# Three matmuls without a use at the end of TensorE's slot 0, in a cross-attention and mixture-of-experts kernel

## The chip, the cores and the metric

The kernel runs on one core of a Trainium2 chip (trn2). The metric is the device time of one execution in microseconds (us). A core has five engines that run their own instruction streams and meet at semaphores: TensorE (PE; its weight loads are shown apart as PEld), VectorE (DVE), ScalarE (ACT), GpSimd (POOL) and SyncE (SP), which here only issues DMAs. TensorE's clock is granted by the chip: a stretch shown with clock 1.00 runs at 2.4 GHz, one shown with 0.50 at 1.2 GHz.

## The reference

2048 tokens of width 256 go through a cross attention over 512 keys with 16 heads of 16, and then through a layer of 8 experts with one expert per token. Cut to what matters:

```python
x = x + xattn(layernorm(x), ctx, ...)
#   q, k, v quantised per head; attn = softmax(q k^T) quantised to 255 levels; out = (attn @ v) @ Wp + bp
x = x + ffn(layernorm(x), ...)
#   idx = argmax(x @ router^T)
#   for e in experts:  g = bitlinear(x, wg[e]); u = bitlinear(x, wu[e])
#                      y = bitlinear(square(relu(g)) * u, wd[e]); out += where(idx == e, y, 0)
```

`bitlinear` rounds its input per token to whole numbers up to 127 and its weights to -1, 0 or 1 times a scale.

## The kernel before

The 2048 tokens are 16 tiles of 128. Every engine runs the same function `tile_work(t)` for t = 0 to 15, with its own body: the first four tiles are unrolled, tiles 4 to 11 are a loop with two turns of four tiles, the last four are unrolled again. Each `tile_work` has eight slots (`u` = 0 to 7), one for each pair of heads, and the order in a slot is written out by hand. Around the pairs of the tile `t` the slots also carry the later stages of earlier tiles: `back1` is tile t-1 (projection, second norm, routing), `ffn1` is t-2 (mask, gate and up products), `ffn2` is t-3 (rounding of the hidden values), `ffn3` is t-4 (down products, result).

For a pair of heads the path is: TensorE's `score` (L1436, two matmuls 48x512 at once, into one of two score buffers), VectorE's maximum `s_max` (L994), GpSimd's bias `nb` (L792, L796), ScalarE's exponential `probs` (L638, two instructions), a DMA transpose (L469), and TensorE's `values` (L1457). `score(t, u + 2)` waits until the exponentials of two pairs earlier have read its buffer. So slot 0 of tile t scores pair 2, slot 1 scores pair 3, and so on; slots 6 and 7 score pairs 0 and 1 of the next tile.

In TensorE's slot 0 stand, in this order: the scores of pair 2, the values of pair 6 of the tile before, `spread_mask(ffn1)` (L1553, eight transposes, waiting for VectorE's `mask` L1177), and the second half of the queries of the next tile (L1410). Slot 1 begins with the scores of pair 3, then the values of pair 7 and 12 of the 16 down products of `ffn3` (`down`, L1575). The down products write the first half of the PSUM bank `ffn`; the gate and up products (L1524) write all of it in slots 3 to 6. VectorE reads it for `h` (L1213) in slot 7, and ScalarE reads the down result for `y_part` (L608) in slot 2. `down(ffn3, 0)` waits for `h` of tile t-3 by `h_done`.

`fill(count)` (L1585) is already there: it issues matmuls of ones by ones, 128x512, into `ffn`. It is called 80 times in all in the set-up and in the first tiles, up to 95.4 us. `L343` and `L372` are lines of the wait helper and the loop's registers.

Of the kernel before, what the change touches and what calls it, by code (L numbers as in the profile page):

```python
# [19 lines left out]
def cross_attention_moe(nc, x, ctx_t, wq, wkv, wp, biases, router, w_experts, out):  # L20
# [39 lines left out]
    with ctx:  # L60
# [9 lines left out]
        def signal(name, per_tile=1):  # L70
            return Signal(sem(name), per_tile)
# [228 lines left out]
        h_done = signal("h_done")  # L300
# [15 lines left out]
        y_part_done = signal("y_part_done")  # L316
# [6 lines left out]
        def shift(tile, by):  # L323
            return tile[0], tile[1] + by

        def number(tile):

            return tile[1] if tile[0] is None else None

        def exists(tile):  # L330

            return tile[0] is not None or 0 <= tile[1] < TILES
# [5 lines left out]
        def after(eng, what, tile, nth=None):  # L338


            if not exists(tile):
                return
            eng.wait_ge(what.sem, what.value(tile, what.per_tile if nth is None else nth))  # L343
# [39 lines left out]
        def is_last(t):  # L383

            return number(t) == TILES - 1
# [1003 lines left out]
        def _(pe):  # L1389
            def add_bias(to, which):  # L1390

                nc.tensor.matmul(to, ones_b[:, 0:P], bias3[:, which * D:(which + 1) * D], start=True, stop=False)
# [13 lines left out]
            def queries(t, c):  # L1406
                if c == 0:
                    after(pe, lnT1_done, t)
                    add_bias(front[:, 0:D], 0)
                ins = nc.tensor.matmul(front[:, 0:D], lnT1[:, c, :], wq_sb[:, c, :], start=False, stop=(c == DC - 1))  # L1410
                if c == DC - 1:
                    ins.then_inc(q_psum.sem, 1)
# [12 lines left out]
            def score(t, pair):  # L1425

                t, pair = unit(t, pair)
                if not exists(t):
                    return
                if pair == 0:  # L1430
                    after(pe, qT_done, t)
                before, b_pair = unit(t, pair - 2)
                for j in range(2):
                    after(pe, exp_done, before, 2 * b_pair + j + 1)
                    r = slice(j * SLOT, j * SLOT + ROWS)
                    last = nc.tensor.matmul(scores[pair % 2][:, j, :], qT[r, parity(t), pair, :],  # L1436
                                            kT[r, pair, :], start=True, stop=True)
                last.then_inc(scores_done.sem, 1)
# [102 lines left out]
            def route(t):  # L1541

                if number(t) == 0:
                    pe.wait_ge(got_router, 16)
                after(pe, lnT2_done, t)
                product(back[:, 0:EXPERTS], lambda c: lnT2[:, c, :], lambda c: rT[:, c, :]) \
                    .then_inc(logits_psum.sem, 1)
# [9 lines left out]
            def down(t, part):  # L1557
                if part == 0:

                    if number(t) == 0:  # L1560
                        pe.wait_ge(w_ready, 3 * EXPERTS)
                    if number(t) in (TILES - 4, TILES - 1):
                        after(pe, exp_done, LAST)
                    elif number(t) == TILES - 3:
                        after(pe, h_done, t)
                    elif number(t) == TILES - 2:
                        after(pe, y_part_done, shift(t, -2))
                    else:
                        after(pe, h_done, shift(t, 1))
                each = DC * EXPERTS // FFN_PARTS  # L1570
                if part * each % EXPERTS == 0:
                    after(pe, hm_done, t, part * each // EXPERTS + 1)
                for i in range(part * each, (part + 1) * each):
                    c, e = i // EXPERTS, i % EXPERTS
                    last = nc.tensor.matmul(result_bank(t), masked_hidden(t)[:, c, e, :], dn_w[:, c, e, :],  # L1575
                                            start=(i == 0), stop=(i == DC * EXPERTS - 1))
                if part == FFN_PARTS - 1:
                    last.then_inc(y_psum.sem, 1)
# [3 lines left out]
            def fill(count):  # L1582

                for i in range(count):
                    nc.tensor.matmul(ffn[:, :], ones_b[:, 0:P], ones_b[:, :], start=True, stop=True)  # L1585
# [9 lines left out]
            def turn_attention(t):  # L1595
                if number(t) != TILES - 1:
                    after(pe, maskT_done, shift(t, -1))
                turn_norm(t, back, attn, attn_done, attnT_psum)

            def turn_first_norm(t):  # L1600
                after(pe, qT_done, shift(t, -1))
                turn_norm(t, front, ln1, ln1_done, lnT1_psum)
# [4 lines left out]
            def turn_last_probs(j):  # L1607

                if j == 0:
                    pe.wait_ge(idents_ready, 3)  # L1610
                after(pe, exp_done, LAST, HEADS - 1 + j)
                for k in range(KC):
                    last = nc.tensor.transpose(probs_bank(j)[:, k, :], probs[:, RING - 1, j, k * P:(k + 1) * P],
                                               ident_h[:, :])
                last.then_inc(last_probs_psum, 1)
# [7 lines left out]
            def tile_work(t):  # L1623
                ahead, ahead2, ahead3 = shift(t, 1), shift(t, 2), shift(t, 3)
                back1, ffn1, ffn2, ffn3 = shift(t, -1), shift(t, -2), shift(t, -3), shift(t, -4)
                for u in range(PAIRS):
                    if is_last(t) and u == 7:
                        turn_last_probs(0)
                        route(NEXT_LAST)
                    score(t, u + 2)  # L1630
                    if u == 2:
                        if exists(ffn3):
                            down(ffn3, 3)
                        if exists(back1):
                            turn_attention(back1)
                    if u == 6:
                        if exists(ffn1):
                            gate_up(ffn1, 3)
                    values(t, u - LAG)
                    if u == 0:  # L1640
                        if exists(ffn1):
                            spread_mask(ffn1)
                        if exists(ahead):
                            if number(t) == 0:
                                queries(ahead, 0)
                            queries(ahead, 1)
                    if u == 1:
                        if exists(ffn3):
                            down(ffn3, 0)
                            down(ffn3, 1)  # L1650
                            down(ffn3, 2)
                    if u == 3:
                        if exists(back1):
                            projection(back1)
                        if exists(ffn1):
                            gate_up(ffn1, 0)
                    if u == 4:
                        if exists(ahead):
                            turn_queries(ahead)
                        if exists(ffn1):  # L1660
                            gate_up(ffn1, 1)
                    if u == 5:
                        if exists(ffn1):
                            gate_up(ffn1, 2)
                        if exists(ahead2):
                            turn_first_norm(ahead2)
                    if u == 6:
                        if exists(back1):
                            turn_second_norm(back1)
                    if u == 7:  # L1670
                        if exists(back1) and not is_last(t):
                            route(back1)
                        if exists(ahead2):
                            queries(ahead2, 0)
                    if t[0] is None and 8 * t[1] + u < len(FILL):
                        fill_slot(8 * t[1] + u)
                    if t[0] is None and 8 * t[1] + u == W_FROM - 1:

                        pe.wait_ge(w_abs_ready, 3 * ABS_SPLIT)
                        pe.wait_ge(w_abs_ready_dve, 3 * (EXPERTS - ABS_SPLIT))  # L1680
                        nc.tensor.matmul(ffn[:, 0:3 * EXPERTS], ones[:, :],
                                         w_abs[:, :, :].rearrange("p m e -> p (m e)"),
                                         start=True, stop=True).then_inc(w_sum_psum, 1)
# [87 lines left out]
```

## Time and profile before

| | us |
|---|---|
| median of three runs | 362.33 |
| lowest and highest of them | 361.01 and 363.94 |
| the profiled execution, its own time | 358.91 |
| its span, from the first to the last instruction | 357.1 |
| time outside its span | 1.8 |
| mean granted clock of TensorE in the span | 0.947 |

The profiled execution is 3.4 us (0.9%) shorter than the median. Durations are read from it.

### The profile page before, as it was taken

The numbers are of one execution on the slowest core, as the hardware profiler recorded it, in microseconds if no ns is written. First come the engines' busy times: TensorE is split into PE (matmuls) and PEld (weight loads), VectorE is DVE, ScalarE is ACT, GpSimd is POOL, SyncE is SP. The second block draws the span as 40 slices with busy tenths as digits, with TensorE's granted clock in tenths as the row PEclk, the third lists the DMA queues.
The fourth block names the chain that finished last, engine by engine and source line by source line (L and its number), as shares of the span: only waits on it lengthen the run. The fifth ranks groups of instructions, "written<-read, shape, count | busy, mean of one in ns | idle before, by whom it ended". The sixth has DMA issues, their size and how long they took to land.

```text
span 357.1 us, 9163 instructions
## 1 busy us (share of the span) xinstructions
PE 320.4 (90%) x2556; PEld 179.3 (50%) x2580; DVE 317.3 (89%) x714; ACT 290.6 (81%) x699; POOL 165.0 (46%) x503
## 2 busy tenths in 40 slices
PE   8988799888889989999899999999998999898884
PEld 3643345444446455555455555556454546465543
DVE  7797889899999999999899999997999999888654
ACT  1589897879898999989898989897989899887321
POOL 6312325977744445354534445453544444434441
PEclk9999589999998999899989999987989999989989
DMA  7995466776776968779877776765789878876001
GB/s 262 395 322 96 90 111 129 125 133 121 144 124 131 150 134 157 140 136 143 137 141 142 140 153 139 155 132 118 154 125 165 130 150 122 150 133 128 7 17 44
DMA packets 154389, 50.21 MB, mean 141 GB/s; under 512 B 144814, under 2 KB 151982, under 8 KB 154352
## 3 DMA queue, kind: packets, MB, share of 16 engines
q1 hardware_dynamic: 152448, 45.06, 65.9%
q10 hardware_dynamic: 1904, 4.72, 3.6%
q8 instruction: 16, 0.26, 0.3%
q14 instruction: 21, 0.17, 0.1%
HBM read 12.20 MB, written 2.10 MB: 40 GB/s over the span
## 4 chain that ended last, share of the span: by engine, by line
PE 29%; DVE 26%; issue 13%; ACT 12%; SPq 8%; POOL 5%; DMA 5%; ACTq 0%; POOLq 0%; DVEq 0%
DVE s_max L994 14%; ACT probs L638 8%; SPq L469 5%; DMA probsT<-probs 5%; PE scores L1436 4%; PE ffn L1575 3%; PE heads_out L1457 2%; PE scores L1524 2%; PE back L1536 2%; PE scores L1475 2%; PE ffn L1524 2%; PE front L1410 1%; PE scores L1575 1%; SPq L485 1%; POOL nb L796 1%
## 5 line engine op out<-in xcount | busy, mean ns | idle before, releaser
L638 ACT ACTIVATE probs<-scores,nb,q_scale 128x512 uint8<-128x512 f32 x256 | 197.3, 779 | 27.5 <-POOL nb L796 25.3
L994 DVE TENSOR_REDUCE s_max<-scores 128x2 f32<-128x1024 f32 x128 | 155.8, 1217 | 16.0 <-PE scores L1436 15.4
L792 POOL TENSOR_TENSOR nb<-s_max,q_nscale 128x2 f32<-128x2 f32 x128 | 25.5, 200 | 136.7 <-DVE s_max L994 118.4
L1436 PE MATMUL scores<-kT,qT 48*128 48x512 bf16 x256 | 74.4, 404 | 9.9 <-ACT probs L638 7.1
L1524 PE MATMUL ffn<-gu_w,am 128*128 128x512 bf16 x210 | 54.5, 380 | 4.3 <-DVE am L1196 3.6
L1457 PEld LDWEIGHTS heads_out<-V,probsT 128*128 128x128 f16 x1024 | 36.9, 97 | 31.0 <-issue 20.5
L1436 PEld LDWEIGHTS scores<-kT,qT 48*128 48x128 bf16 x256 | 18.4, 93 | 67.2 <-ACT probs L638 45.8
L638 ACT ACTIVATION_READ_ACCUMULATOR probs<-scores,nb,q_scale 128x1 f32 x256 | 51.3, 200 | 0.0
L1457 PE MATMUL heads_out<-V,probsT 128*128 128x16 f16 x1024 | 45.8, 171 | 3.2 <-DMA probsT<-probs 3.2
L796 POOL TENSOR_TENSOR nb<-nb,ln_levels 128x2 f32<-128x2 f32 x128 | 31.3, 245 | 10.0
L1524 PEld LDWEIGHTS ffn<-gu_w,am 128*128 128x128 bf16 x224 | 19.1, 97 | 22.8 <-DVE am L1196 4.2
L1575 PE MATMUL ffn<-dn_w,hm 128*128 128x256 bf16 x192 | 29.4, 305 | 0.0
L1585 PE MATMUL ffn<-ones_b 128*128 128x512 bf16 x72 | 21.8, 413 | 0.8 <-issue 0.5
L1575 PEld LDWEIGHTS ffn<-dn_w,hm 128*128 128x128 bf16 x192 | 19.0, 109 | 6.7 <-issue 2.9
L1410 PE MATMUL front<-wq_sb,lnT 128*128 128x256 f32 x64 | 22.1, 436 | 0.0
L1196 DVE TENSOR_TENSOR am<-maskT,aT 128x1024 bf16<-128x1024 bf16 x32 | 21.0, 661 | 1.1 <-ACT maskT L582 1.1
L766 POOL TENSOR_TENSOR rstd<-var,minus_half 128x1 f32<-128x1 f32 x32 | 17.8, 556 | 2.5
L1196 DVE TENSOR_TENSOR hm<-maskT,hT 128x1024 bf16<-128x1024 bf16 x26 | 17.9, 687 | 0.0
L582 ACT ACTIVATE qT<-front 128x1024 bf16<-128x1024 bf16 x16 | 16.4, 1028 | 0.6 <-PE front L1420 0.2
L1536 PE MATMUL back<-wp_sb,attnT 128*128 128x256 f32 x64 | 16.4, 379 | 0.0
L857 POOL TENSOR_TENSOR y<-y_part,x 128x256 f32<-128x256 f32 x15 | 12.4, 830 | 7.2 <-ACT y_part L608 7.1
L1397 PE MATMUL back<-rT,lnT 128*128 128x8 f32 x64 | 9.8, 261 | 5.5 <-ACT lnT L582 5.2
(181 smaller groups left out, 536.0 us busy)
## 6 DMA issues: line engine op xcount, KB each, us to landing
w_raw<-in_w_experts ACTq DMA_DIRECT2D x5, 768.0 KB, 13.3
w_raw<-in_w_experts SPq DMA_DIRECT2D x3, 768.0 KB, 13.3
x_ln<-in_x SPq DMA_DIRECT2D x16, 128.0 KB, 2.4
x_res<-in_x SPq DMA_DIRECT2D x16, 128.0 KB, 2.3
out_x<-y SPq DMA_DIRECT2D x16, 128.0 KB, 1.9
probsT<-probs SPq DMA_TRANSPOSE x127, 3.1
ctxT<-in_ctx_t ACTq DMA_DIRECT2D x1, 512.0 KB, 3.5
wkv_sb<-in_wkv SPq DMA_DIRECT2D x2, 256.0 KB, 7.1
```

The costliest lines, as they stand in the source:

```text
L638: nc.scalar.activation(low[:, j, :, 0], scores[i][:, j, :], ACT.Exp, bias=nb[:, i, j:j + 1], scale=q_scale[:, parity(t), hd:hd + 1], accum ...
L792: nc.gpsimd.tensor_tensor(nb0[:, i, :], s_max[:, i, :], q_nscale[:, parity(t), 2 * pair:2 * pair + 2], ALU.mult) \
L796: nc.gpsimd.tensor_tensor(nb[:, i, :], nb0[:, i, :], ln_levels[:, :], ALU.add) \
L994: nc.vector.tensor_reduce(s_max[:, pair % 2, :], scores[pair % 2][:, :, :], axis=AX.X, op=ALU.max) \
L1196: nc.vector.tensor_tensor(to[:, c, :, :], maskT[:, tile_slot(t, 4), :, :], src[:, c, :].unsqueeze(1).broadcast_to([P, EXPERTS, P]), ALU.mu ...
L1410: ins = nc.tensor.matmul(front[:, 0:D], lnT1[:, c, :], wq_sb[:, c, :], start=False, stop=(c == DC - 1))
L1436: last = nc.tensor.matmul(scores[pair % 2][:, j, :], qT[r, parity(t), pair, :], kT[r, pair, :], start=True, stop=True)
L1457: last = nc.tensor.matmul(heads_out[:, hd * HD:(hd + 1) * HD], probsT[:, pair % RING, j * KC + k, :], V[:, k, hd * HD:(hd + 1) * HD], star ...
L1524: last = nc.tensor.matmul(gate_bank(t), am[:, c, e, :], gu_w[:, c, e, :, :].rearrange("p a n -> p (a n)"), start=(i == 0), stop=(i == DC * ...
L1536: nc.tensor.matmul(back[:, 0:D], attnT[:, c, :], wp_sb[:, c, :], start=False, stop=False)
L1575: last = nc.tensor.matmul(result_bank(t), masked_hidden(t)[:, c, e, :], dn_w[:, c, e, :], start=(i == 0), stop=(i == DC * EXPERTS - 1))
L1585: nc.tensor.matmul(ffn[:, :], ones_b[:, 0:P], ones_b[:, :], start=True, stop=True)
```

## The change

In every tile that has down products (t = 4 to 15) TensorE now issues three matmuls without a use at the end of slot 0, after the queries. As they write the bank `ffn`, two waits stand before them: for `h` of tile t-3, which reads that bank, and for `y_part` of tile t-5, which reads the down result of the tile before.

```diff
@@ tile_work of TensorE, u == 0
                             if number(t) == 0:
                                 queries(ahead, 0)
                             queries(ahead, 1)
+                        if exists(ffn3):
+                            after(pe, h_done, ffn2)
+                            after(pe, y_part_done, shift(ffn3, -1))
+                            fill(3)
                     if u == 1:
                         if exists(ffn3):
                             down(ffn3, 0)
```

## Rows read from the trace of the kernel before

**Rows 1.** The page's first part and its clock by slices
```profile
PE 320.4 (90%) x2556; PEld 179.3 (50%) x2580; DVE 317.3 (89%) x714; ACT 290.6 (81%) x699; POOL 165.0 (46%) x503
...
PEclk9999589999998999899989999987989999989989
```

**Rows 2.** Windows of whole tiles: us, busy by engine, clock, DMA, GB/s
```profile
108.80:127.66 18.86, 17.82 (x156) 10.37 (x153) 17.84 (x40) 16.94 (x42) 8.56 (x30) 0.91 0.79 140
...
202.52:220.69 18.17, 16.79 (x154) 9.69 (x151) 17.32 (x40) 16.73 (x42) 8.58 (x30) 1.00 0.71 144
...
238.88:258.53 19.65, 18.77 (x157) 10.76 (x154) 17.53 (x40) 16.92 (x42) 8.65 (x30) 0.84 0.66 133
258.53:277.19 18.66, 17.59 (x154) 10.20 (x152) 17.93 (x40) 16.96 (x42) 8.67 (x30) 0.91 0.86 143
```

**Rows 3.** Windows at the clock's first and last fall after set-up, and inside two stretches
```profile
108.60:108.80 0.20, 0.20 (x9) 0.20 (x9) 0.20 (x2) 0.20 (x1) 0.20 (x1) 0.92 0.91 189
340.80:341.00 0.20, 0.20 (x6) 0.14 (x3) 0.20 (x3) 0.00 (x0) 0.00 (x0) 0.69 0.00 0
...
108.80:112.00 3.20, 3.20 (x28) 1.99 (x25) 2.89 (x6) 3.18 (x8) 1.28 (x4) 0.50 0.58 126
...
238.60:245.20 6.60, 6.60 (x46) 3.89 (x46) 5.08 (x12) 5.48 (x13) 2.20 (x7) 0.50 0.59 119
```

**Rows 4.** Timeline, TensorE, tile 10 at clock 1.00: start, us, instruction
```profile
220.69 0.62 PE L1553 MATMUL back<-ident_b,mask 128*128 128x128 bf16 x8
221.15 0.65 PE L1410 MATMUL front<-wq_sb,lnT 128*128 128x256 f32 x2
221.74 0.43 PE L1436 MATMUL scores<-kT,qT 48*128 48x512 bf16 x2
...
223.71 0.89 PE L1436 MATMUL scores<-kT,qT 48*128 48x512 bf16 x2
...
226.43 0.39 PE L1436 MATMUL scores<-kT,qT 48*128 48x512 bf16 x1 [0.37 <-ACT probs L638]
```

**Rows 5.** Timeline, VectorE, the same tile
```profile
219.42 0.41 DVE L1213 TENSOR_TENSOR h<-g_square,ffn 128x256 f32<-128x256 f32 x1
...
222.86 1.21 DVE L994 TENSOR_REDUCE s_max<-scores 128x2 f32<-128x1024 f32 x1
...
225.08 1.21 DVE L994 TENSOR_REDUCE s_max<-scores 128x2 f32<-128x1024 f32 x1
```

**Rows 6.** Timeline, TensorE, tile 4 with a stretch at the low clock
```profile
108.80 1.04 PE L1553 MATMUL back<-ident_b,mask 128*128 128x128 bf16 x8
...
110.73 0.61 PE L1436 MATMUL scores<-kT,qT 48*128 48x512 bf16 x2
```

**Rows 7.** Timeline, VectorE: tile 4
```profile
111.38 1.23 DVE L994 TENSOR_REDUCE s_max<-scores 128x2 f32<-128x1024 f32 x1 [0.24 <-PE scores L1436]
...
113.65 1.22 DVE L994 TENSOR_REDUCE s_max<-scores 128x2 f32<-128x1024 f32 x1
```

**Rows 8.** Timeline, VectorE: tile 6, pair 4; tile 7, pair 6; tile 8, pair 6
```profile
150.79 1.23 DVE L994 TENSOR_REDUCE s_max<-scores 128x2 f32<-128x1024 f32 x1 [0.36 <-PE scores L1436]
...
173.94 1.23 DVE L994 TENSOR_REDUCE s_max<-scores 128x2 f32<-128x1024 f32 x1 [0.73 <-PE scores L1436]
...
193.34 1.23 DVE L994 TENSOR_REDUCE s_max<-scores 128x2 f32<-128x1024 f32 x1 [0.35 <-PE scores L1436]
```

**Rows 9.** Fills that are there: the line, and groups of three
```profile
L1585 PE MATMUL ffn<-ones_b x72: 376/379/634, 24.1 to 95.4; 128*128 128x512 bf16 x72
...
43.41 1.49 PE L1585 MATMUL ffn<-ones_b 128*128 128x512 bf16 x3
...
47.97 0.81 PE L1585 MATMUL ffn<-ones_b 128*128 128x512 bf16 x3
```

**Rows 10.** Who waited for whom, 100 to 335 us: total, times, longest
```profile
DVE s_max L994 <- PE scores L1436: 10.1, 18, 1.5
...
PE heads_out L1457 <- DMA probsT<-probs: 3.2, 6, 1.2
```

**Rows 11.** Timeline, ScalarE: tile 10, the result read in slot 2
```profile
226.53 0.48 ACT L608 ACTIVATE y_part<-ffn,y_scale 128x256 f32<-128x256 f32 x1
```

## The prediction

> **What bounds the kernel now.** The page's first part comes first: TensorE is busy 90% of the span, VectorE 89%, ScalarE 81% [rows 1]. No engine has a fifth of its time free, and the shares don't tell whether three more matmuls per tile fit in. The clock line shows that TensorE runs at the full clock nearly everywhere, with dips [rows 1]. Reading the clock in 0.2 us steps over the whole span gives where the dips lie: after the set-up there are seven stretches at 0.50 (1.2 GHz), all others are at 1.00. They begin at 108.7, 146.3, 183.9, 238.5, 258.9, 313.5 and 340.9 us; six last some 3.4 us and one, at 238.5, lasts 6.8 [rows 3], where the first and the last of the seven falls stand, and the inside of the first stretch and of the long one. The last is behind tile 15's slots, so six fall in tiles that the change touches: 4, 6, 8, 11, 12 and 15.
>
> The windows cut at the start of `spread_mask` give the price of a dip. A tile without one takes 18.17 us; I looked at five more, four at 18.05 to 18.23 and one (tile 7) at 19.20 with a DMA transpose that came 1.2 us late [rows 2, 10]. A tile with a dip takes 18.86 or 18.66, the one with the long dip 19.65 [rows 2]. A dip costs 0.5 to 0.7 us, the long one 1.5; all six together 0.7 + 0.6 + 0.5 + 1.5 + 0.5, and 0.5 taken for tile 15, some 4.3 us. In a dip of 3.4 us TensorE does 1.7 us less work, so two thirds of that loss are taken up by slack, and it is then worth asking where the slack is.
>
> In a tile at full clock VectorE and ScalarE lead. The scores of pair 3 start at 221.74 and end at 222.17, and `s_max` takes them up at 222.86: 0.69 us of slack [rows 4, 5]. TensorE waits again inside the scores of pair 4 (0.89 us for two matmuls that take 0.39 side by side, so 0.5 idle) and for 0.37 in the scores of pair 5, both for ScalarE [rows 4]. In a tile with a dip it is the other way: the scores of pair 3 end at 111.34 and `s_max` starts at 111.38, having waited 0.24 us for them [rows 6, 7]. There TensorE is the bound from the transposes on.
>
> **The change part by part.** Nothing is removed, and no DMA or other queue is moved. Two waits and three matmuls are added in 12 tiles, 36 matmuls.
>
> The duration of one. A lone fill is shown with 379 ns at the full clock, three with 0.81: (0.81 - 0.379) / 2 = 0.216 us for each that follows. At the low clock 634 ns and 1.49: 0.428 each [rows 9]. So three fills hold TensorE for 0.65 us, or for 1.28 in a dip. Queued behind them on TensorE are the scores of pair 3, the values of pair 7, and the down products.
>
> The waits. `h` of tile t-3 ends at 219.83, the fills' place in tile 10 is at 221.7 [rows 4, 5]; `y_part` of tile t-5 ended a tile less a slot earlier, as that of this tile is read in slot 2 at 226.53 [rows 11]. Both are over, and the first is one that `down` makes anyway a slot later. I take nothing for their arrival. Issuing them costs TensorE's sequencer something that no row shows by itself: the scores start without an idle time behind the queries [rows 4], so it runs ahead there. I take 0.05 us for each tile, between 0 and 0.2.
>
> A tile at the full clock. The scores of pair 3 end 0.65 later, at 222.82, against 222.86: just hidden. The scores of pair 4 start at 224.36 for 223.71 and, with both halves ready, end at 224.79 for 224.60, against `s_max` at 225.08: hidden. TensorE is then 0.2 behind, and the 0.37 us at pair 5 take that up. So such a tile pays the 0.05. The cover is thin: with none of it, it would pay 0.65. Six tiles: 0.3 us, from 0 to 3.9.
>
> A tile with a short dip. Tile 4: `s_max` of pair 3 moves from 111.38 to 112.66. VectorE's own work until the next `s_max` takes 113.65 - 111.38 = 2.27 us without a gap [rows 7], so pair 4 moves by the same 1.28. TensorE itself is at that point only 0.65 behind, since what the fills push out of the dip runs at the full clock, if the dip lasts as long as now. Further down VectorE has idle time ahead of pair 6, where it waits for TensorE; 0.35 us of that stands in tile 8 and 0.73 in tile 7 [rows 8], so the 1.28 shrinks to about 0.9. Tile 6 gets there by another way: `s_max` of pair 4 already waited 0.36 us for the scores [rows 8], which leaves 1.28 - 0.36 = 0.9. So 0.86 us for each of tiles 4, 6, 8 and 12, and 0.65 for tile 15, which has no queries in slot 0 and more slack: 4.1 us, from 0 (the slack takes it up, as it took two thirds of the dip) to 5 x 1.28 = 6.4.
>
> The tile with the long dip, 11. The clock stayed low there for a second 3.4 us. With 1.28 us more of matmuls in the first part, it may well rise after the first 3.4. That gives back up to 1.5 - 0.6 = 0.9 and costs the 0.86 of a short dip. I take 0, from -0.9 to 1.3.
>
> Do the fills prevent dips? All six dips begin between 0.5 us before and 0.4 us after the start of a `spread_mask`. The fills stand 1.0 us behind that start [rows 4], so a dip that comes is there before them, and the nearest fills ahead of it are those of the tile before, some 17 us earlier. What TensorE does in slots 6 and 7, just ahead of a dip, isn't changed. The Trainium skill, TensorE: Matmul & The Clock Gate, section "What's actually happening", says that the throttled state is the default and activity releases it, which speaks for the change. By that rule the fills ought to raise the clock; where they stand the trace gives them only the release of the long dip.
>
> Sum: 0.3 + 4.1 + 0 = 4.4 us. On the profiled execution 358.91 + 4.4 = 363.3. The runs' median is 3.4 us above that execution, which I can't put down to a row, so I add the same 4.4 to it: 362.33 + 4.4 = 366.7, 1.2% slower. All ends low is -0.9, all high 11.6.
>
> **The rivals.** (a) The fills are hidden, in the dips too. For it: of the 1.7 us that TensorE loses in a dip only 0.6 come out in the tile. Against it: that slack is used up by the dip, as `s_max` then waits for the scores in tiles 4 and 6 [rows 7, 8]. It would give 0 to 1.5 us more, some 363.0.
>
> (b) The dips go: faster. The mechanism is the clock in slot 0 and around it, at tiles 4, 6, 8, 11, 12, 15. If the fills keep the clock at 1.00 there, the 4.3 us come back and each tile pays only the 0.05: 4.3 - 0.6 = 3.7 us less, 358.6, or 355.2 for the profiled execution. It decides for faster as soon as more than half of the dips are gone. Against it is the order in time above; for it, that a tile's timing moves a little with the fills, and so where dips fall is not fixed. The rule of the Trainium skill named above is the one that makes this outcome.
>
> (c) The cover in the full-clock tiles isn't there. The slack at pair 3 is 0.69 against 0.65, and any issue time tips it over; also the longer tiles with dips may lead to more dips. With 0.65 in six tiles and two dips more (at 0.6 + 0.86 each): 3.9 + 4.1 + 2.9 = 10.9 at the far end, half of that in the middle beyond the forecast: some 8, that is 370.3.
>
> (d) A wait that holds TensorE: `h` is ready 1.9 us before the fills, so it would need VectorE to fall back by as much. That is no case of weight.
>
> **How the numbers follow.** A measurement of this kernel can tell about 1% from no change, 3.6 us. The forecast (365.0 to 368.5) has a chance of 0.45, (a) 0.29, (b) 0.12, (c) 0.14. The forecast's slim lower end lies inside 1%, with 0.04. So slower by over 1% is 0.41 + 0.14 = 0.55, within 1% is 0.29 + 0.04 = 0.33, faster by over 1% is 0.12. The range leaves out (b), and the far half of (c): from 361.5, the low end of (a), to 371.0.
>
> **What the profile after should show.** 36 fills at L1585 beyond 100 us, between L1410 and the scores of pair 3, with 0.81 us for three at the full clock and up to 1.5 in a dip. In full-clock tiles `s_max` of pair 3 starts without a wait, or one under 0.1, and a tile takes 18.1 to 18.3 us. In tiles with a dip the wait of `s_max` for the scores of pair 3 grows from 0.24 to about 1.5, the tile takes 19.4 to 19.8, and the total of VectorE's waits for scores rises from 10.1 us [rows 10] to about 15. Dips begin where they do now, close to a `spread_mask`, five to seven of them, none over 3.5 us long. The prediction is wrong if the dips become fewer (b), if tiles with dips stay at 18.8 (a), or if full-clock tiles take 18.7 or more (c).

## The result, and the profile after

| | before | changed |
|---|---|---|
| median of six executions each, us | 361.86 | 366.61 |
| lowest to highest | 360.65 to 363.94 | 365.34 to 370.06 |
| ratio, 95% interval | | 1.0154, 1.0111 to 1.0197 |
| profiled execution, its own time | 358.91 | 366.56 |
| its span, mean granted clock | 357.1, 0.947 | 364.8, 0.935 |

The kernel became 4.75 us slower by the medians, 1.5% by the ratio. Here and below a ratio is formed from the executions within 1.5% of the fastest of the same kernel on that chip, while a median is that of all executions. The profiled pair differs by more, 7.65 us, as the profiled execution of before lay 3 us under its median.

The first lines of the changed kernel's page, to be read against [rows 1]. All engines have done the same work but TensorE, and VectorE's share has fallen from 89 to 86%: it waits more.
```profile
PE 326.3 (89%) x2580; PEld 182.2 (50%) x2616; DVE 313.7 (86%) x714; ACT 290.2 (80%) x699; POOL 164.3 (45%) x503
...
L1585 PE MATMUL ffn<-ones_b 128*128 128x512 bf16 x96 | 32.9, 449 | 2.5 <-issue 1.8
...
L1585 PEld LDWEIGHTS ffn<-ones_b 128*128 128x128 bf16 x116 | 12.1, 112 | 11.8 <-issue 5.8
```
The weight loads of the fills are 116 for 80 before, so all 36 ran. Of their matmuls only two of three have a record (96 for 72); where a group of three is shown as two with an idle time "issue" ahead, the first stood there.

Who waited for whom in the changed kernel, 100 to 345 us, against [rows 10]:
```profile
DVE s_max L994 <- PE scores L1436: 17.2, 19, 1.5
```
VectorE's waits for scores have grown by 7 us, from 10.1 us in 18 waits to 17.2 in 19. Few waits, each longer: a cost that sits in some tiles. How much of the 7 us is owed to the fills one pair can't tell: second profiles, which follow below, show 13.1 us in 19 waits without the fills and 16.4 in 20 with them.

Windows of five whole tiles of the changed kernel, 8 to 12, with the columns of [rows 2]:
```profile
187.69:207.22 19.53, 18.21 (x155) 10.29 (x154) 17.70 (x40) 16.85 (x42) 8.57 (x30) 0.91 0.66 136
207.22:225.39 18.17, 16.92 (x156) 9.86 (x155) 17.32 (x40) 16.71 (x42) 8.54 (x30) 1.00 0.70 144
225.39:245.00 19.61, 18.24 (x155) 10.37 (x154) 17.41 (x40) 16.70 (x42) 8.59 (x30) 0.91 0.66 134
245.00:263.17 18.17, 16.91 (x156) 9.88 (x155) 17.33 (x40) 16.71 (x42) 8.60 (x30) 1.00 0.71 144
263.17:282.87 19.70, 18.44 (x155) 10.62 (x155) 17.87 (x40) 16.84 (x42) 8.63 (x30) 0.91 0.78 136
```
The clock column sorts these tiles. At clock 1.00 a tile takes 18.17 us with its three fills, to the hundredth what it took without them [rows 2]. With a dip (clock 0.91) it takes 19.5 to 19.7, where it took 18.7 to 18.9.

The timeline of TensorE in tile 10, which has a dip, against [rows 6]:
```profile
225.39 0.77 PE L1553 MATMUL back<-ident_b,mask 128*128 128x128 bf16 x8
225.96 1.16 PE L1410 MATMUL front<-wq_sb,lnT 128*128 128x256 f32 x2
227.34 1.06 PE L1585 MATMUL ffn<-ones_b 128*128 128x512 bf16 x2 [0.22 <-issue]
228.33 0.61 PE L1436 MATMUL scores<-kT,qT 48*128 48x512 bf16 x2
```
and VectorE in the same tile, against [rows 7]:
```profile
228.98 1.22 DVE L994 TENSOR_REDUCE s_max<-scores 128x2 f32<-128x1024 f32 x1 [1.36 <-PE scores L1436]
...
235.88 1.23 DVE L994 TENSOR_REDUCE s_max<-scores 128x2 f32<-128x1024 f32 x1 [0.48 <-PE scores L1436]
```
The queries are shown up to 227.12; a matmul behind them starts 0.06 us ahead of their shown end [rows 4], so at 227.06, and the scores start at 228.33: 1.27 us for three fills at the low clock, for which 1.28 was worked out. VectorE has nothing to do in that time and stands for 1.36 us at pair 3. The second line is pair 6 of the same tile.

In tile 9, at the full clock, the maximum of pair 3 has no wait at all:
```profile
208.38 0.59 PE L1585 MATMUL ffn<-ones_b 128*128 128x512 bf16 x2
208.91 0.39 PE L1436 MATMUL scores<-kT,qT 48*128 48x512 bf16 x2
...
209.38 1.21 DVE L994 TENSOR_REDUCE s_max<-scores 128x2 f32<-128x1024 f32 x1
```

The 7.7 us between the two spans divide so. Tile 4's `spread_mask` starts 1.14 us later (109.94 for 108.80), ahead of the first of the new fills: chance between executions. Tiles 4 to 14 take 210.57 us for 204.50, 6.07 more; tile 15 takes 17.48 for 17.10; what is left, under 0.1 us, lies behind it. Within tiles 4 to 14, seven have a dip and take 19.64 in the mean, four have none; in the profile of before five had one, six none. No dip is longer than 3.5 us.

### The profile page after: what moved, and what is told of

Its sections match the earlier page's. It is cut to its first block, busy times and chain, and to the rows that moved or that the text cites. A ratio compares the mean times of both kernels' runs of the same rounds, so it can differ in the third digit from the quotient of the medians.

```text
span 364.8 us, 9235 instructions
## 1 busy us (share of the span) xinstructions
PE 326.3 (89%) x2580; PEld 182.2 (50%) x2616; DVE 313.7 (86%) x714; ACT 290.2 (80%) x699; POOL 164.3 (45%) x503
## 4 chain that ended last, share of the span: by engine, by line
PE 35%; DVE 28%; issue 12%; ACT 12%; POOL 5%; SPq 3%; DMA 2%; POOLq 0%; ACTq 0%; DVEq 0%
DVE s_max L994 16%; ACT probs L638 8%; PE scores L1436 5%; PE ffn L1585 3%; PE front L1410 3%; PE back L1536 3%; PE ffn L1524 2%; PE heads_out L1457 2%; DMA probsT<-probs 2%; PE scores L1524 2%; PE back L1553 2%; SPq L469 2%; POOL nb L796 2%; PE back L1397 2%; PE back L1538 1%
## 5 line engine op out<-in xcount | busy, mean ns | idle before, releaser
L1436 PE MATMUL scores<-kT,qT 48*128 48x512 bf16 x256 | 71.2, 405 | 10.1 <-ACT probs L638 7.0
L1436 PEld LDWEIGHTS scores<-kT,qT 48*128 48x128 bf16 x256 | 17.0, 93 | 68.2 <-ACT probs L638 49.1
L1585 PE MATMUL ffn<-ones_b 128*128 128x512 bf16 x96 | 32.9, 449 | 2.5 <-issue 1.8
L1524 PEld LDWEIGHTS ffn<-gu_w,am 128*128 128x128 bf16 x224 | 19.1, 98 | 24.3 <-DVE am L1196 5.9
L1575 PE MATMUL ffn<-dn_w,hm 128*128 128x256 bf16 x192 | 26.2, 281 | 0.0
L1410 PE MATMUL front<-wq_sb,lnT 128*128 128x256 f32 x64 | 24.4, 475 | 0.0
L1575 PEld LDWEIGHTS ffn<-dn_w,hm 128*128 128x128 bf16 x192 | 17.4, 100 | 5.0 <-issue 2.7
L1585 PEld LDWEIGHTS ffn<-ones_b 128*128 128x128 bf16 x116 | 12.1, 112 | 11.8 <-issue 5.8
L1536 PE MATMUL back<-wp_sb,attnT 128*128 128x256 f32 x64 | 16.4, 379 | 0.0
```

Of the source, the lines that this page charges most:

```text
L1524: last = nc.tensor.matmul(gate_bank(t), am[:, c, e, :], gu_w[:, c, e, :, :].rearrange("p a n -> p (a n)"), start=(i == 0), stop=(i == DC * ...
L1536: nc.tensor.matmul(back[:, 0:D], attnT[:, c, :], wp_sb[:, c, :], start=False, stop=False)
```

## The experiments

All ratios are to the kernel before, run beside it on the same chip. The mean granted clock of each execution is a measure of its dips: 3.4 us at the low clock are 0.005 of it.

**The kernel before, a second profile.** No edit.

> The kernel before, unchanged, for a second profile. All theories: tiles without a stretch at the low clock take 18.0 to 18.3 us, tiles with a short one 18.6 to 18.9. The count of such stretches in tiles 4 to 15 is asked for: 5 to 7 if the 6 of the first profile are typical; 8, as in the changed kernel's profile, if that count is chance from execution to execution and not owed to the change. One open point of the forecast hangs on it: a stretch of 6.8 us is seen again in the kernel before or not.

363.89 us, one execution. Five dips in tiles 4 to 14 and one in tile 15, and one of them long. One of the five isn't near a `spread_mask` but in the middle of tile 7, 7.6 us behind it, just after TensorE had waited 0.75 us for a late transpose; that tile takes 20.67 us. Tiles 10 and 11, and the inside of the long dip (tile 8's end into tile 9):
```profile
206.20:212.60 6.40, 6.40 (x44) 3.66 (x43) 5.26 (x13) 5.29 (x13) 2.51 (x10) 0.50 0.64 129
226.64:245.24 18.60, 17.67 (x150) 10.31 (x152) 17.42 (x40) 16.82 (x42) 8.59 (x30) 0.91 0.70 140
245.24:263.41 18.17, 16.80 (x154) 9.66 (x152) 17.33 (x40) 16.72 (x42) 8.60 (x30) 1.00 0.71 144
```
Tile 10 without the fills, in a short dip, takes 18.60; with them it takes 19.61 above. This is the cleanest pair: the fills cost 1.0 us in that tile. Pairs 3 and 6 of VectorE in it:
```profile
229.22 1.23 DVE L994 TENSOR_REDUCE s_max<-scores 128x2 f32<-128x1024 f32 x1 [0.34 <-PE scores L1436]
...
236.12 1.23 DVE L994 TENSOR_REDUCE s_max<-scores 128x2 f32<-128x1024 f32 x1 [0.48 <-PE scores L1436]
```
The wait at pair 3 grew from 0.34 to 1.36 us, 1.02 more, and the tile by 1.01. The wait at pair 6 is 0.48 in both: it gives nothing back.

**The waits alone.**

```diff
                         if exists(ffn3):
                             after(pe, h_done, ffn2)
                             after(pe, y_part_done, shift(ffn3, -1))
-                            fill(3)
```

> The two waits of the change without the three matmuls. Theory (the cost is TensorE's time ahead of the scores of pair 3): no change from before, 0.997 to 1.003, full-clock tiles at 18.0 to 18.3 us. Rival (the cost is issuing or waiting at that place): 1.005 to 1.015, and VectorE waits longer for scores in tiles at the full clock too.

362.16 us, ratio 0.9984 (0.9893 to 1.0076). Tiles 9 and 10, at the full clock, take 18.16 us. Neither the arrival nor the issue of the waits costs anything that can be seen in them; the time as a whole is known only within 0.9%. Its profile has seven dips in tiles 4 to 14, two of them long, and yet its time is that of before. So five to seven dips are what an execution without fills has by chance.

**The same fills one step later.**

```diff
-                        if exists(ffn3):
-                            after(pe, h_done, ffn2)
-                            after(pe, y_part_done, shift(ffn3, -1))
-                            fill(3)
                     if u == 1:
                         if exists(ffn3):
+                            after(pe, h_done, ffn2)
+                            after(pe, y_part_done, shift(ffn3, -1))
+                            fill(3)
                             down(ffn3, 0)
```

> The same waits and three matmuls, moved from the end of slot 0 to slot 1 behind the scores of pair 3 and the values of pair 7, just ahead of the down products. Theory (in a dip the scores of pair 3 come 1.28 us late and VectorE waits): the maximum of pair 3 is again no more than 0.3 us late, only the scores of pair 4 are up to 0.65 us late, a tile with a dip takes 19.1 to 19.4 us for 19.5 to 19.8, and the ratio to before is 1.004 to 1.010. Rival (what counts is TensorE's time in the tile, wherever it stands): 1.012 to 1.018 as in the changed kernel, dip tiles 19.5 to 19.8. Rival (what counts is the number of dips): as many dips as the changed kernel's 8, and the ratio follows them.

The four executions took 364.27, 366.48, 379.28 and 379.83 us. The ratio of 1.0091 (0.9978 to 1.0204) is of the first two only; the other two are another thing than what was expected. The profiled one is among them, with a mean clock of 0.883. Tiles 9 and 10 of it, and the inside of a dip:
```profile
209.43:229.89 20.46, 19.45 (x158) 11.17 (x158) 17.68 (x40) 16.87 (x42) 8.52 (x30) 0.83 0.65 128
229.89:250.37 20.48, 19.46 (x159) 11.17 (x159) 17.69 (x40) 16.90 (x43) 8.60 (x30) 0.83 0.63 128
...
229.20:235.80 6.60, 6.37 (x41) 3.69 (x43) 5.16 (x13) 5.63 (x13) 2.45 (x9) 0.50 0.60 124
```
From tile 6 on each tile has a long dip, ten in a row, each beginning 0.4 to 1.0 us ahead of a `spread_mask`, and tiles 6 to 14 take 20.3 to 20.7 us. The other long execution has the same mean clock, 0.882; the two short ones have 0.934 and 0.944, and none of these three was profiled. Earlier in the same execution tile 4, with a short dip, took 19.09 us, where 19.1 to 19.4 was expected and the changed kernel has 19.71: moved behind the scores, the fills delay them no more (`s_max` of pair 3 waits 0.24 us, as before), and the tile is 0.6 shorter. That is one tile; the time as a whole can't tell, since the order of the tiles against the dips outweighs it. The third theory, that the number of dips rules, fits the profiled execution in kind: it has eleven, ten of them long, for the eight expected.

**Two fills ahead of where the dips begin.** In slot 7, into the bank `front`, which is free there.

```diff
                     if u == 7:
+                        if exists(shift(t, -3)) and exists(ahead2):
+                            after(pe, lnT1_done, ahead2)
+                            for i in range(2):
+                                nc.tensor.matmul(front[:, :], ones_b[:, 0:P], ones_b[:, :], start=True, stop=True)
                         if exists(back1) and not is_last(t):
                             route(back1)
```

> No fills in slot 0. Two matmuls 128x512 of ones into the free bank front instead, in slot 7 of tiles 3 to 13, between the values and the routing, where TensorE waits some 0.3 us for ScalarE and just ahead of where the dips begin. Theory (the fills of the change came too late in the tile to prevent a dip, ones ahead of it can): fewer dips in tiles 4 to 14, 0 to 3 for 5, and a ratio of 0.988 to 0.997. Rival (dips don't depend on such matmuls at all): 5 or 6 dips, and a ratio of 0.999 to 1.004, as the two are mostly hidden in the wait.

Four executions, 355.90 to 367.34 us, median 362.39 against 362.50; too wide for a ratio. But the profile (361.62 us) shows no dip in tiles 4 to 14. Its tiles 8 and 10:
```profile
187.58:206.23 18.65, 17.42 (x152) 9.68 (x154) 17.62 (x40) 16.89 (x42) 8.59 (x30) 1.00 0.70 140
224.39:242.56 18.17, 17.05 (x154) 9.71 (x154) 17.32 (x40) 16.73 (x42) 8.59 (x30) 1.00 0.72 144
```
A dip can be prevented, then, by matmuls at the right place. Could it be the delay that they cause, and not their work? TensorE just ahead of tile 10, first with them, then without, in the first profile of before:
```profile
222.02 0.38 PE L1674 MATMUL front<-ones_b 128*128 128x512 bf16 x1
222.26 0.61 PE L1397 MATMUL back<-rT,lnT 128*128 128x8 f32 x4
...
218.56 0.61 PE L1397 MATMUL back<-rT,lnT 128*128 128x8 f32 x4 [0.32 <-ACT lnT L582]
```
(One of the two fills has a record.) The routing behind them, L1397, starts 2.13 us ahead of `spread_mask` with them (224.39) and 2.13 without (220.69 [rows 4]): the fills stand wholly in a wait of TensorE for ScalarE and delay nothing here. What differs is that TensorE works in that wait.

**The same with more rounds.** No edit.

> The two matmuls in slot 7 alone, repeated with more rounds, as the first time its executions lay between 355.9 and 367.3 us. Theory (they prevent most dips, and late DMA transposes made the spread): mean granted clock of 0.955 to 0.98 in all executions against 0.93 to 0.957 of before, no or one dip in tiles 4 to 14, ratio 0.985 to 0.998. Rival (without dips nothing is won): 0.998 to 1.005 with the higher clock.

361.69 us, ratio 0.9983 (0.9945 to 1.0020), mean clock 0.964 over twelve executions against 0.941 over 23 of before. The clock is what the theory expected, the time is the rival's: nothing that can be told from no gain. The profile has two dips in tiles 4 to 14, both in the middle of a tile (tiles 4 and 5, which take 20.02 and 21.03 us). Such a tile isn't owed to the fills of slot 7: the second profile of before has one (20.67), and so have those of the waits alone (tile 5, 20.78) and of one fill in slot 0 (tile 5, 21.41). Two rows say where the gain isn't. Tile 8 takes 18.65 us without a dip (above, and 18.64 here) and took 18.67 with one, so there the dip had cost nothing. And TensorE waits longer for late transposes, here:
```profile
PE heads_out L1457 <- DMA probsT<-probs: 5.2, 7, 1.5
```
against 3.2 in 6 waits in both profiles of before [rows 10], and 0.9 and 3.3 in the two of the changed kernel. The four other profiles with fills in slot 7 have 5.0, 4.9, 5.1 and 1.6. That these waits are owed to the missing dips isn't shown.

**The change and the fills of slot 7 together.** Both edits.

> The change (three matmuls in slot 0) together with the two in slot 7 that left tiles 4 to 14 without a dip. Theory (the change costs only in dips; at the full clock its fills are hidden): few or no dips, full-clock tiles at 18.1 to 18.3 us with the fills of slot 0 in them, and the ratio to before is that of the slot-7 fills alone, 0.98 to 1.002. Rival (the fills cost at the full clock too): 1.008 or more.

360.84 us, ratio 0.9941 (0.9901 to 0.9982), mean clock 0.967. This is the changed kernel with two more matmuls in most tiles, and it is 2% faster than the changed kernel on the same chip (ratios 0.9941 and 1.0157). Its tile 10:
```profile
225.43:243.59 18.16, 17.20 (x157) 9.92 (x156) 17.32 (x40) 16.71 (x42) 8.59 (x30) 1.00 0.72 145
```
and what VectorE does in it:
```profile
225.29 1.21 DVE L994 TENSOR_REDUCE s_max<-scores 128x2 f32<-128x1024 f32 x1
227.59 1.21 DVE L994 TENSOR_REDUCE s_max<-scores 128x2 f32<-128x1024 f32 x1
```
No wait, 18.16 us, with five matmuls without a use in the tile. With the dips gone the change costs nothing that can be seen. It is the only kernel whose interval lies below 1, but the medians of all executions, 360.84 and 361.83, are only 0.3% apart, and its interval overlaps that of the slot-7 fills alone (0.9945 to 1.0020). That the fills of slot 0 win something beside those of slot 7 isn't shown.

**The changed kernel, a second profile and more times.** No edit.

> The changed kernel, unchanged, for a second profile and more times. Ratio 1.010 to 1.020 again. Theory (the fills make the low clock rise after 3.4 us where it stayed low for 6.8): no stretch of 6.8 us in tiles 4 to 15, while profiles of kernels without the fills have shown one, one and two. Rival (chance): a long stretch here too. Full-clock tiles at 18.0 to 18.3 us, tiles with a short dip 19.5 to 19.8.

367.61 us for 361.83, ratio 1.0157 (1.0095 to 1.0219). Five dips in tiles 4 to 14, in a time as long as the first profile's with seven. None is long. Tiles 10 and 12:
```profile
225.73:245.25 19.52, 18.11 (x158) 10.57 (x157) 17.44 (x40) 16.77 (x42) 8.55 (x30) 0.93 0.66 134
...
264.80:283.27 18.47, 17.14 (x155) 9.89 (x155) 18.02 (x40) 16.83 (x42) 8.65 (x30) 1.00 0.79 145
```
Tile 12 without a dip takes 18.47 us with its fills; with a dip it had taken 18.66 before [rows 2]. Tiles 4, 8 and 12, where a turn of the loop begins or the loop ends, are longer than 18.17 with no dip at all (19.13, 18.65 and 18.47 here), and so is tile 6 (18.40 in the second profile of before, 18.64 in the first of the changed kernel).

**Six fills in slot 0.** `fill(3)` becomes `fill(6)`.

> Six matmuls for three in slot 0. Theory (0.69 us of cover at the full clock, which three fills of 0.216 us just use up): the maxima of pair 3 now wait 0.5 to 0.7 us for the scores at the full clock, and such a tile takes 18.5 to 18.9 us for 18.17; a tile with a dip 20.0 to 21.2. Ratio 1.030 to 1.050. Rival (at the full clock there is much more cover than that): full-clock tiles stay at 18.1 to 18.3 us, ratio 1.018 to 1.028.

381.09 us, ratio 1.0518 (1.0451 to 1.0584), just over the 1.030 to 1.050 expected. Every one of the twelve tiles has a short dip, and tiles 4 to 14 take 20.35 to 20.52 us, so it says nothing of the full clock. Its tile 10:
```profile
231.93:252.40 20.47, 19.06 (x158) 11.02 (x158) 17.42 (x40) 16.84 (x42) 8.64 (x30) 0.92 0.63 128
```

**Six fills in slot 0 with the two of slot 7.** To see the cover at the full clock.

> Six matmuls in slot 0 and the two in slot 7. With six alone every tile had a dip, so that kernel showed nothing of the cover at the full clock; with the slot-7 fills most tiles should be free of dips. Theory (cover of 0.69 us at pair 3, of which six fills overrun 0.6 us): full-clock tiles 18.5 to 18.9 us, and VectorE waits about 0.6 us for the scores of pair 3 in each. Rival (the delay is given back later in the tile): the wait is there, but the tile stays at 18.1 to 18.3 us. Ratio 1.01 to 1.03 by the first, 0.99 to 1.00 by the second.

364.87 us, ratio 1.0086 (1.0040 to 1.0133), a little under the 1.01 to 1.03 expected. No dip in tiles 4 to 14. Tiles 9 and 10:
```profile
203.36:222.15 18.79, 17.86 (x162) 10.22 (x160) 17.42 (x40) 16.71 (x42) 8.54 (x30) 1.00 0.69 139
222.15:240.94 18.79, 17.85 (x161) 10.22 (x160) 17.41 (x40) 16.72 (x42) 8.60 (x30) 1.00 0.70 139
```
and VectorE in tile 10:
```profile
224.91 1.22 DVE L994 TENSOR_REDUCE s_max<-scores 128x2 f32<-128x1024 f32 x1 [0.53 <-PE scores L1436]
```
Six fills of 0.216 are 1.30 us; less the cover of 0.69 read from [rows 4, 5] that leaves 0.61; the tile is 18.79 - 18.17 = 0.62 longer. The cover is what it was read as, three fills just fit into it, and what goes past it is not given back.

**One fill in slot 0.** `fill(3)` becomes `fill(1)`.

> One matmul for three in slot 0. Theory (in a dip the delay of the scores of pair 3 goes into the tile nearly whole, at the full clock it is hidden): a tile with a short dip takes 18.9 to 19.3 us (0.43 us on top of 18.7), full-clock tiles 18.0 to 18.2 us, ratio 1.003 to 1.008. Rival (the cost comes in once the slack is gone, so it is not proportional): dip tiles stay at 18.6 to 18.8 us and the ratio is 0.998 to 1.002.

362.62 us, ratio 0.9967 (0.9922 to 1.0011). Six dips in tiles 4 to 14, none long. Tiles 9 and 10:
```profile
206.24:224.42 18.18, 16.76 (x155) 9.75 (x153) 17.33 (x40) 16.74 (x42) 8.59 (x30) 1.00 0.72 144
224.42:243.25 18.83, 17.59 (x154) 10.29 (x153) 17.51 (x40) 16.70 (x42) 8.63 (x30) 0.91 0.69 139
```
In the tile the expected cost is there, at the low end and below it: 18.83 for 18.60 in tile 10, 19.10 in tile 8 for 18.67 before. In the ratio it isn't: 1.003 to 1.008 was expected and lies outside the interval. Its mean clock is 0.946, that of the executions of before on that chip 0.935, so it had less time at the low clock; that one fill already ends the long dips would do that, but isn't shown by one profile.

**Three fills in slot 7 for two.** Nothing in slot 0.

> Three matmuls for two in slot 7, nothing in slot 0. Theory (two are enough to keep the clock up, what is left of dips in tiles 4 to 14 comes from tiles that a late DMA transpose held up): the same mean clock of 0.955 to 0.98, tiles 0 to 0.2 us longer, ratio 0.996 to 1.005. Rival (more fills keep the clock up more): clock 0.97 to 0.985 and a ratio of 0.985 to 0.995.

362.83 us, ratio 0.9973 (0.9934 to 1.0011), mean clock 0.959 against 0.935 of before on that chip: no better than two, which had 0.964 against 0.941.

The five profiles with fills in slot 7 settle what those do. In tiles 4 to 14, 55 in all, not one dip begins near a `spread_mask` (from 1.2 us ahead of it to 1.4 behind); the four that there are begin 6.5 to 12.1 us behind it. In the eight profiles without them 53 of 88 such tiles have a dip there. Tile 15 is the check within each kernel, as the fills stand only in slot 7 of tiles 3 to 13 and none stands ahead of it: it has its dip near the `spread_mask` in all thirteen profiles.

What the fills of slot 0 cost in one tile, from the windows of each profile:

| fills in slot 0 | tile at the full clock, us | tile 10 with a short dip, us | wait of `s_max` at pair 3 in it, us |
|---|---|---|---|
| 0 | 18.17 | 18.60 | 0.34 |
| 1 | 18.18 | 18.83 | 0.56 |
| 3 | 18.17 | 19.61, 19.52 | 1.36, 1.23 |
| 6 | 18.79 | 20.47 | 2.20 |

In each row the tile with the dip takes 18.17 us, the wait at pair 3 and another 0.1. Nothing of that wait is given back later in the tile.

## Why the prediction was right, and where it was off

The forecast was 4.4 us slower, and the medians lie 4.75 apart. By its steps:

**Full-clock tiles pay nothing: right.** 0.05 us was taken; it is 0.00 (18.17 and 18.17), so the 0.3 us of that term were not there. The cover of 0.69 us, read from one pair of starts, was confirmed by six fills with the dips taken away. The waits cost nothing. Rival (c)'s first half, a cover that fails, is out.

**A tile with a short dip pays 0.86: right in kind, a little small, and reached by a step that failed.** It is 1.0 in tile 10 and 0.86 in tile 8 (19.53 for 18.67). The tiles take 19.5 to 19.8 us in both profiles, for the 19.4 to 19.8 given. The step that failed is the shrinking. The prediction let the whole 1.28 us of the fills arrive at VectorE and then took some 0.4 off, for VectorE's idle time ahead of pair 6. That wait stays, 0.48 us with the fills and 0.48 without: VectorE waits there for scores of TensorE, which come as much later as everything else. The smaller figure arises at pair 3 itself. The wait there was expected at about 1.5 and is 1.31 in tile 4 (0.24 without the fills), 1.36 in tile 10 (0.34) and 0.80 in tile 8 (none); what it grows by is 0.8 to 1.1 us, and in tile 10 this passes on whole. That 0.86 comes near is luck in this part. Rival (a), which took the dips' slack for free, is out.

**The long dip: as forecast.** Three profiles without fills in slot 0 and without those of slot 7 (two of before, one with the waits alone) have four long dips in tiles 4 to 14 among 17; two of the changed kernel have none among 12. A tile with a long dip took 19.65 [rows 2], one with a short dip and fills takes as much, so the two cancel. One fill in slot 0 has six dips and six fills have eleven in those tiles, none long. The one case against: the same fills behind the scores let the clock stay low for 6.8 us ten times in a row. That the fills in slot 0 end a long dip rests on counts, not on an experiment of its own.

**The number of dips: the forecast's 5 to 7 was too narrow for one profile, the reason against (c) holds.** The first profile has eight with tile 15, for six. But the second has six, and the waits alone gave eight. The mean clock over ten executions of the changed kernel is 0.940, over 30 of before, on two chips, 0.942. The change doesn't add dips that can be told from chance. What it does is make each dearer. The profiled pair could therefore not agree with the sum: it differs by 7.65 us for 4.4, and the 3.25 between them are more than covered by the 1.1 ahead of the first new fill and the 2.9 of two more dips at 0.6 + 0.86.

**The fills of slot 0 prevent no dip: right; that the kernel would win 3.7 us without dips: wrong.** The argument by order in time, that the fills stand behind the point where a dip begins, is borne out from both sides: in slot 0 they leave the mean clock where it was, in slot 7 they lift it to 0.964. The rule of the Trainium skill (TensorE: Matmul & The Clock Gate, "What's actually happening"), that activity releases the throttle, agrees with the slot-7 runs, where the mean clock is 0.964 for 0.941. The term that was mis-sized is rival (b)'s price of a dip. It came from comparing tiles with a dip to 18.17, also for tiles 4, 6, 8 and 12, which are longer by themselves: tile 8 costs 18.65 without and 18.67 with, tile 12 18.47 and 18.66, tile 10 18.17 and 18.60. VectorE's waits at pairs 3 and 4 in the five dip tiles of the first profile, 0.24, 0.36, none, 1.45 and 0.37 us, come to 2.4. So the 4.3 us were nearer to half of that. With the dips near `spread_mask` gone the ratios are 0.9983, 0.9973 and, with the fills of slot 0, 0.9941, where the price would have given 0.99; only the last interval leaves out 1. The rest of the missing gain may lie in the late transposes; it stays open.

## What to carry to other kernels

Work that is added to an engine with 10% idle time is free where another engine leads, up to the slack there (here 0.69 us), and costs most of its length where this one does; cut the trace by the state that decides it (here the clock) and read the slack of the next consumer in each kind of tile, before summing. Before calling a difference between two tiles the price of something, compare the same tile of another execution: the first tile of a loop turn is not the same as its third. Matmuls without a use act on the clock by where they stand: in a wait ahead of the low stretch they prevented it at no cost, behind its start they only lengthened the path, and one step further on two of four executions had the clock low for longer.

## What the runs showed of the hardware

In tiles 4 to 14 of the thirteen profiles TensorE's clock fell 60 times, 53 of them within 1.2 us of the first transpose of `spread_mask`. No long wait came before these: in the first profile of before TensorE's longest wait in the 6 us ahead of each of its five was 0.32 us, the one for ScalarE in slot 7. The other seven falls lie in the middle of a tile, six of them within or just behind a wait of 0.75 to 1.66 us for a late transpose. Two matmuls 128x512 in slot 7, some 2.4 us ahead of `spread_mask` and inside that wait of 0.32 us, raised the mean granted clock from 0.941 to 0.964; with a third it was 0.959, for 0.935 on that chip.

A tile's length and its dips can lock onto each other. With the fills in slot 1 the profiled execution had a dip of 6.8 us in each of ten tiles and took 380 us; a second one with the same mean clock took 379, the two others, at a higher clock, 364 and 366. With six fills in slot 0 all twelve tiles had a short dip. In both profiles the tiles and the dips come some 20.5 us apart. The first is the widest spread that one kernel showed here, 15.6 us, and the mean clock sorts its executions (0.882 and 0.883 against 0.934 and 0.944). What makes one execution lock and another not stays open.
